# First stage with token rows spread by DMA, values in 16 columns and feed-forward ahead of the rotation; attention's tail with five score banks

**Profiler page.** One profiled execution on the slowest core, in us unless ns is written; L12 is line 12 of the kernel. 1 busy time (PEld: TensorE's weight loads), 2 busy tenths in 40 slices (PEclk: granted clock), 3 DMA queues, 4 the chain that ended last, 5 costly groups with the idle time before them and its releaser, 6 DMA issues. The chain is left out here.

```text
span 985.5 us, 25281 instructions
## 1 busy us (share of the span) xinstructions
PE 862.6 (88%) x9414; PEld 461.0 (47%) x9414; DVE 801.8 (81%) x1697; ACT 726.1 (74%) x1493; POOL 290.6 (29%) x329
## 2 busy tenths in 40 slices
PE   3999999999999999999899899898999999899960
PEld 3666533333333333333334776543444444377750
DVE  6665899999999999999842664599999999847885
ACT  2656438888888888888876555688999999867741
POOL 4866311111111000000003676501444442014560
PEclk9999959999999999999989899879999999989985
DMA  5579681644445353330007778595544442556717
GB/s 170 200 262 338 253 210 50 209 101 113 113 102 120 86 124 77 75 67 23 14 8 185 234 243 247 138 232 117 119 110 91 99 80 47 136 187 185 225 75 255
DMA packets 119385, 140.92 MB, mean 143 GB/s; under 512 B 20109, under 2 KB 82138, under 8 KB 118624
## 3 DMA queue, kind: packets, MB, share of 16 engines
q1 hardware_dynamic: 113888, 127.45, 47.5%
q0 software_dynamic: 5376, 11.85, 4.1%
HBM read 77.63 MB, written 63.25 MB: 143 GB/s over the span
## 5 line engine op out<-in xcount | busy, mean ns | idle before, releaser
L974 ACT ACTIVATE probsB<-psB 128x512 f32<-128x512 f32 (+2 forms) x640 | 310.1, 565 | 75.9 <-PE psB L1029 49.3
L174 DVE TENSOR_REDUCE mxB<-psB 128x1 f32<-128x512 f32 x428 | 245.9, 642 | 9.2 <-PE psB L151 8.1
L1022 PE MATMUL psB<-q_groups,k_groups 64*128 64x512 bf16 (+3 forms) x768 | 206.4, 332 | 17.1 <-DVE mxB L174 8.3
L151 PE MATMUL psB<-k_groups,q_groups 64*128 64x512 bf16 (+2 forms) x740 | 205.6, 338 | 1.8 <-PEq L408 1.8
L1050 PE MATMUL psB<-probsB,vB 128*32 128x512 f32 (+3 forms) x1536 | 165.8, 504 | 0.7 <-ACT probsB L974 0.5
L1862 ACT ACTIVATE psD<-psD 128x896 f32<-128x896 f32 (+2 forms) x192 | 153.5, 800 | 9.2 <-PE psD L1916 8.7
L1022 PEld LDWEIGHTS psB<-q_groups,k_groups 64*128 64x128 bf16 x768 | 67.8, 94 | 162.7 <-ACT probsB L974 140.2
L1791 DVE TENSOR_REDUCE sumsD<-psD 128x1 f32<-128x128 f32 (+3 forms) x256 | 113.3, 482 | 7.0 <-PE psD L1939 4.9
L1916 PE MATMUL psD<-k_groups,q_groups 64*128 64x512 bf16 (+3 forms) x384 | 103.3, 343 | 14.1 <-ACT psD L1862 3.4
L174 DVE TENSOR_REDUCE mx2B<-psB 128x2 f32<-128x256 f32 (+3 forms) x188 | 102.6, 596 | 11.0 <-PE psB L158 9.5
L1029 PE MATMUL psB<-hide_laterB,chooseB 64*128 64x64 bf16 (+1 forms) x1024 | 109.8, 205 | 0.0
(11 more groups left out here) (240 smaller groups left out, 1552.5 us busy)
## 6 DMA issues: line engine op xcount, KB each, us to landing
v<-vaugA SPq DMA_DIRECT2D x4, 2048.0 KB, 8.8
vB<-v SPq DMA_DIRECT2D x16, 512.0 KB
q_groups<-q SPq DMA_DIRECT2D x32, 200.0 KB
k_groups<-k SPq DMA_DIRECT2D x32, 200.0 KB
back<-emptyB POOLq DMA_DIRECT2D x16, 256.0 KB, 3.8
q<-hiA SPq DMA_DIRECT2D x12, 256.0 KB, 6.5
k<-hiA SPq DMA_DIRECT2D x12, 256.0 KB, 5.8
q_groups<-q SPq DMA_DIRECT2D x32, 96.0 KB
```

The costliest lines, as they stand in the source:

```text
L151: ins = nc.tensor.matmul(bank[:, to:to + w], self.q[r, s, a, t * P:t * P + P], self.k[r, s, a, HALF * c:HALF * c + w], start=True, stop=(c ...
L174: return nc.vector.tensor_reduce(dst, src, AX.X, ALU.max)
L974: nc.scalar.activation(probs[:, n % DEEP, 0:w], st[n % BANKS][:, 0:w], ACT.Exp, scale=DH ** -0.5).then_inc(exp_done, 1)
L1022: ins = nc.tensor.matmul(bank[:, to:to + w], k[half[r], s, hq // 2, jt * P:jt * P + P], q[half[r], s, hq // 2, i0:i0 + w], start=True, sto ...
```

**Timings so far.**

| what | value |
|---|---|
| median of 3 runs | 987.8 us |
| the profiled execution, its own time | 987.3 us |
| its span in the profile | 985.5 us |
| busy: PE / DVE / ACT / POOL | 862.6 / 801.8 / 726.1 / 290.6 us |
| first stage | 0 to about 120 us |
| attention | about 120 to 532 us |
| store of 256 KB, `q<-hiA`, issue to landing, median | 6.5 us |
| store of values, `v<-vaugA`, 4 of 2048 KB | 8.8 us |
| load of values, `vB<-v`, 16 of 512 KB | no time shown |

**Computes.**

```python
xn = layernorm(x)                                  # (4, 1024, 128)
Q, K, V = rope(xn @ Wq.T), rope(xn @ Wk.T), xn @ Wv.T   # 16 heads of 8
s = softmax_causal(Q @ K.T / sqrt(8)) @ V @ Wo.T

lt = xn[:, 1:17]                                   # tokens 1..16
even, odd = lt[:, ::2], lt[:, 1::2]                # 8 rows each
m1 = (even[:, :4, :, None] * odd[:, :4, None, :]).reshape(4, 512, 128)
m2 = (even[:, 4:, :, None] * odd[:, 4:, None, :]).reshape(4, 128, 512)
h = gelu(xn @ W1.T + scale * xn @ m1.T + b1)       # m1, m2 of each sequence
g = silu(h @ W2.T + scale * h @ m2.T + b2)
x = x + s * g
```

**Modification.**

- `outer`, its one-hot constant `pick` (512 KB) and its PSUM reads are gone. ScalarE instead issues two transfers for each sequence: the eight rows of `xn` to a DRAM scratch `first` as soon as the first two token tiles are normalised, and `first` back to all 128 partitions (512 KB in SBUF). `weights` reads SBUF.
- The values' blocks have 16 columns instead of 32, in SBUF, in DRAM and in the load. The matmul still reads 32 columns, so half of its output rows aren't used.
- For sequence 0: `weights` comes ahead of `rope` on VectorE, the first four feed-forward matmuls come ahead of `project(0, 1)` on TensorE, and gelu comes ahead of the first bf16 copy on ScalarE. A tiny gelu at the start loads its table early.
- In attention, the last 52 of 640 score units (from unit 28 of group 14) use a ring of five banks, two of them from the maxima; `turn_over` for group 15 is at unit 28 of group 14 instead of unit 24.

```diff
-        pick = m.sb("pickA", [P, 8, P])
+        first = m.sb("firstA", [P, 8 * D])
-        vaug = m.sb("vaugA", [P, 2, NT, H, VW])
+        vaug = m.sb("vaugA", [P, 2, NT, H, VC])          # VC = 16, VW = 32
...
                 def weights(b):
-                    dve.wait_ge(outer_done, b + 1)
+                    dve.wait_ge(first_moved, 32 * (b + 1))
...
-                        V.scalar_tensor_tensor(w1e[:, c], ps[:, 0, c], odd[:, j:j + 1], w1[:, c], ALU.mult, ALU.add)
+                        V.scalar_tensor_tensor(w1e[:, c], first[:, c], odd[:, j:j + 1], w1[:, c], ALU.mult, ALU.add)
...
-                    rope(b, 0)
                     if b == 0:
                         weights(b)
+                    rope(b, 0)
...
                 def normalise(b):
...
+                        if t == 1:
+                            act.wait_ge(xn_ready, NT * b + 1)
+                            act.dma_start(A["first"][b].rearrange("o (j c) -> (o j) c", c=D), xn[1:17:2, 0, :]).then_inc(first_moved, 16)
+
+                def spread_first(b):
+                    act.wait_ge(first_moved, 32 * b + 16)
+                    if b:
+                        act.wait_ge(w_ready, b)
+                    act.dma_start(first[:, :], A["first"][b].broadcast_to((P, 8 * D))).then_inc(first_moved, 16)
...
+                act.wait_ge(ready, 1)
+                nc.scalar.activation(warm[:, :], eps[:, :], ACT.Gelu)
                 normalise(0)
+                spread_first(0)
                 columns(0)
...
                     keep_v(b)
+                    gelu(b, 0)
                     if b == 0:
                         first_part(0, 0)
-                    gelu(b, 0)
                     if b + 1 < B:
                         normalise(b + 1)
                         columns(b + 1)
                     first_part(b, 1)
                     second_part(b, 0)
+                    if b + 1 < B:
+                        spread_first(b + 1)
                     second_part(b, 1)
                     gelu(b, 1)
...
-                def outer(b):
-                    for j in range(8):
-                        ins = nc.tensor.matmul(ps[:, j // 4, (j % 4) * P:(j % 4) * P + P], pick[:, j, :], xn[:, 0, :],
-                                               start=True, stop=True)
-                    ins.then_inc(outer_done, 1)
...
                 def feed_forward(b, half):
...
+                    if b == half == 0:
+                        pe.wait_ge(terms_ready, 1)
+                        project(0, 1)
                     pe.wait_ge(v_kept, 2 * b + half + 1)
...
                 turn_rows(0)
-                outer(0)
                 pe.wait_ge(xnT_ready, 2)
                 project(0, 0)
                 values(0)
-                pe.wait_ge(terms_ready, 1)
-                project(0, 1)
                 for b in range(B):
                     pe.wait_ge(w_ready, b + 1)
                     feed_forward(b, 0)
                     if b + 1 < B:
                         pe.wait_ge(terms_ready, 2 * b + 2)
                         turn_rows(b + 1)
-                        outer(b + 1)
                         pe.wait_ge(xnT_ready, 2 * b + 4)
                         project(b + 1, 0)
...
+    LATE = 28
+    WIDER = UNITS * (NQ - 2) + LATE
+    ring_of = lambda n: (0, 1, 2)[n % BANKS] if n < WIDER else (0, 1, 2, 3, 4)[(n - WIDER) % 5]
+    readers = [max((p + 1 for p in range(max(0, n - 5), n) if ring_of(p) == ring_of(n)), default=0) for n in range(UNITS * NQ)]
...
-        st = [ps[:, RING + i, :] for i in range(BANKS)]
+        st = [ps[:, i, :] for i in (4, 5, 6, 2, 3)]
...
-        v = m.sb("vB", [P, QUADS, NT, 4 * VW])
+        v = m.sb("vB", [P, QUADS, NT * 4 * VC + VW - VC])
...
-                    if n >= BANKS:
-                        pe.wait_ge(exp_done, n - BANKS + 1)
-                    bank = st[n % BANKS]
+                    if readers[n]:
+                        pe.wait_ge(exp_done, readers[n])
+                    elif n >= WIDER:
+                        pe.wait_ge(max_read, len(order))
+                    bank = st[ring_of(n)]
...
-                        if todo and todo[0][1] is None:
+                        if todo and todo[0][1] is None and (x < NQ - 2 or e == LATE):
                             turn_over(todo.pop(0)[0])
-                        if todo:
+                        if todo and todo[0][1] is not None:
                             both.append(for_maximum(*todo.pop(0)))
```

More of the change, by code:

```diff
@@ L37 @@
 VW = 32
+VC = 2 * DH
 AUG = 48
@@ L373, in project_and_ffn @@
         scale = m.sb("scaleA", [P, 1])
-        pick = m.sb("pickA", [P, 8, P])
+        first = m.sb("firstA", [P, 8 * D])
         eps, power = m.sb("epsA", [P, NT]), m.sb("powA", [P, NT])
+        warm = m.sb("warmA", [P, NT])
         x = m.sb("xA", [P, NT, D])
@@ L394, in project_and_ffn @@
         projected, v_done, v_kept = m.sem("projectedA"), m.sem("v_doneA"), m.sem("v_keptA")
-        outer_done, odd_ready, w_ready = m.sem("outer_doneA"), m.sem("odd_readyA"), m.sem("w_readyA")
+        first_moved, odd_ready, w_ready = m.sem("first_movedA"), m.sem("odd_readyA"), m.sem("w_readyA")
         terms_ready, roped_ready = m.sem("terms_readyA"), m.sem("roped_readyA")
@@ L402, in project_and_ffn @@
         early_banks = [ps[:, i, :] for i in (0, 1, 4, 5)]
-        consts = [(ident, A["ident"]), (w_proj, A["w_proj0"]), (pick, A["pick"]), (cos, A["cos0"]), (sin, A["sin0"]),
+        consts = [(ident, A["ident"]), (w_proj, A["w_proj0"]), (cos, A["cos0"]), (sin, A["sin0"]),
                   (w1, A["w1T"]), (w2, A["w2T"]), (b1, A["b1c"])]
@@ L493, in weights @@
                         c = slice(j * P, j * P + P)
-                        V.scalar_tensor_tensor(w1e[:, c], ps[:, 0, c], odd[:, j:j + 1], w1[:, c], ALU.mult, ALU.add)
+                        V.scalar_tensor_tensor(w1e[:, c], first[:, c], odd[:, j:j + 1], w1[:, c], ALU.mult, ALU.add)
                     for j in range(4):
                         o = slice(j * 32, j * 32 + 32)
-                        ins = V.scalar_tensor_tensor(w2e[:, :, o], ps[:, 1, j * P:j * P + P].rearrange("p (r q) -> p q r", q=FC),
+                        ins = V.scalar_tensor_tensor(w2e[:, :, o], first[:, HALF + j * P:HALF + j * P + P].rearrange("p (r q) -> p q r", q=FC),
                                                      odd[:, 4 + j:5 + j], w2[:, :, o], ALU.mult, ALU.add)
@@ L753, in offset @@
         return heads.index(hq) * w
+    LATE = 28
+    WIDER = UNITS * (NQ - 2) + LATE
+    ring_of = lambda n: (0, 1, 2)[n % BANKS] if n < WIDER else (0, 1, 2, 3, 4)[(n - WIDER) % 5]
+    readers = [max((p + 1 for p in range(max(0, n - 5), n) if ring_of(p) == ring_of(n)), default=0) for n in range(UNITS * NQ)]
+    assert WIDER % BANKS == 0 and max(n for n, (x, _) in enumerate(stream(NQ - 2))) < WIDER - UNITS * (NQ - 2)
     def read_up_to(n):
@@ L793, in load_values @@
                     b, s = divmod(x, QUADS)
-                    sp.dma_start(v[:, s, :, :], A["v0"][b].rearrange("p (t f) -> p t f", t=NT)[
-                        :, :, s * 4 * VW:(s + 1) * 4 * VW]).then_inc(in_loaded[s], 16)
+                    sp.dma_start(v[:, s, 0:NT * 4 * VC].rearrange("p (t f) -> p t f", t=NT), A["v0"][b].rearrange(
+                        "p (t f) -> p t f", t=NT)[:, :, s * 4 * VC:(s + 1) * 4 * VC]).then_inc(in_loaded[s], 16)
                 def place(x):
@@ L942, in _ @@
                 kept_until.wait_rows(pool)
+                nc.gpsimd.memset(v[:, :, NT * 4 * VC:], 0.0).then_inc(loaded, 1)
                 for x in range(NQ):
@@ L973, in _ @@
                         act.wait_ge(st_done, n + 1)
-                        nc.scalar.activation(probs[:, n % DEEP, 0:w], st[n % BANKS][:, 0:w], ACT.Exp,
+                        nc.scalar.activation(probs[:, n % DEEP, 0:w], st[ring_of(n)][:, 0:w], ACT.Exp,
                                              scale=DH ** -0.5).then_inc(exp_done, 1)
@@ L992, in turn_over @@
                     pe.wait_ge(split, 4 * (x + 1))
-                    pe.wait_ge(loaded, 16)
+                    pe.wait_ge(loaded, 16 + 1)
                     nc.tensor.transpose(mxb[n % RING][0:64, 0:P], parts[:, x % 2, :, :].rearrange("p a r -> p (a r)"),
@@ L1049, in products @@
                         to = offset(heads, hq, w)
-                        ins = nc.tensor.matmul(pv[VW * hq:VW * hq + VW, HALF - w:HALF], v[:, s, jt, VW * hq:VW * hq + VW],
+                        ins = nc.tensor.matmul(pv[VW * hq:VW * hq + VW, HALF - w:HALF], v[:, s, VC * (4 * jt + hq):VC * (4 * jt + hq) + VW],
                                                probs[:, (UNITS * x + at) % DEEP, to:to + w], start=(jt == 0),
@@ L2380, in constants @@
     p = np.arange(P)
-    pick = np.zeros((P, 8, P))
-    for j in range(8):
-        pick[2 * j + 1, j, :] = 1.0
     row = p[:, None, None] % ROWS + ROWS * np.arange(2)[None, :, None]
@@ L2394, in constants @@
```

(3 more changed lines are left out.)

**Predicted.** The prediction took TensorE to bound the first stage and ScalarE to be the natural limit in attention's tail. Its terms 6 + 4 + 5.5 + 0.3, about 16 us, gave 972 us, range 963 to 980 us.

**Effect.** About level: a run takes 0.43% less time than it did.

The changed kernel takes 981.7 us (median of 12 runs, 978.0 to 983.9), the kernel before 986.9 us (median of 12 beside them, 978.2 to 991.3). The ratio is 0.9957, with a 95% interval from 0.9938 to 0.9976: faster by 0.4%, 4 to 5 us, where 16 us had been forecast. The profiled execution took 980.6 us, its span is 978.8 us.

What follows compares the result with a forecast made beforehand.

Steps and rivals of the forecast that it cites:

- TensorE is the bound, so the spreading matmuls' 6 us come off: First stage, sequences 1 to 3: row-spreading matmuls, about 2.2 us each on TensorE's path, would vanish, taking 6 us off.
- Net, 4 us: Opening, sequence 0: TensorE's first feed-forward would start near 20.5 instead of 26.94 us, the second projection filling a gap; 4 us.
- I count half, 5 to 6 us: Attention's tail, 490 to 532 us: later turn-over and five banks recover half of roughly 10 us of ScalarE idle time.
- 0 to 1 us: Halved values: fewer bytes in transfer queues at 0.97 share around 80 us, but TensorE isn't waiting on them; 0 to 1 us.
- The rival that was named: First stage: broadcast queues behind stores, weights stall TensorE 4 to 6 us per sequence, ending near 992 us; slower given 0.04.

**Why the prediction was wrong.**

The prediction was 972 us with a range of 963 to 980; the changed kernel takes 981.7 and the kernel before 986.9 us. The direction was right, by the tail's gain and not by the first stage's; the size was not. The measured outcome has one main cause: the gain is attention's tail alone, and the first stage, from which 10 us had been expected, gave nothing and lost some. The matmuls that were taken off TensorE lay in the shadow of a chain over the other engines, and VectorE's weights now collide with GpSimd. With the tail's change alone the kernel took 977.6 against 987.3 us (9.7 us less); with the first stage's change and the narrower values alone 989.2 against 985.6 us (3.6 us more). The two sum to 6.1 us less; 5.2 us less was measured by the medians, 4.2 by the ratio.

The profiled executions, one of each kernel, split the time as follows. "Tail alone" is the kernel before with the late turn-over and the five banks, "turn-over alone" the same with three banks throughout, "first stage alone" the changed kernel with the old tail. Times are in us; the ends of the stretches are the start of the first stage's last bias add, attention's first copy of its outputs, its copy for group 13, its last copy, and the end of the span:

| stretch | before | changed | tail alone | turn-over alone | first stage alone |
|---|---|---|---|---|---|
| first stage | 120.0 | 122.6 | 120.7 | 120.0 | 121.8 |
| to attention's first copy | 48.5 | 46.9 | 49.5 | 48.8 | 46.9 |
| to group 13's copy | 311.1 | 312.0 | 312.0 | 311.4 | 312.3 |
| to the last copy (the tail) | 52.4 | 44.1 | 44.1 | 47.4 | 53.6 |
| behind attention | 453.5 | 453.2 | 448.4 | 450.5 | 453.7 |

Of the changed kernel's 6.7 us by its trace, the tail gave 8.3 and attention's start 1.6; the first stage took 2.6 and the middle of attention 0.9. The last row belongs to code that no version changed, and it differs by up to 5.3 us, as much as the whole measured gain. So of the 9.7 us of the tail's change alone about 8.3 stand in the tail, and a size that is taken from whole times below can hold a few microseconds that don't stem from the stage it is named after.

- **"TensorE is the bound, so the spreading matmuls' 6 us come off": wrong, the step that failed first.** A busy share of 95% was read as a limit. The 6 us themselves were about right in size, as each of sequences 1 to 3 spent 1.95 us on these matmuls and sequence 0 took 2.90 of the 8.7; that nothing overlaps them doesn't follow from a row whose 0.0 is TensorE's idle time. Behind each sequence's transposes runs a chain over three engines: ScalarE copies the transposed rows, then rounds `roped` to its first bf16 part, GpSimd subtracts, ScalarE rounds the remainder, and only then come the gelus, for which TensorE's feed-forward waits, as it has two PSUM banks to fill. From the start of the transposes to the first gelu it is 5.98 us before (58.56 to 64.54) and 6.00 us after (57.95 to 63.95). The spreading matmuls, 1.95 us, ran inside that chain. Without them TensorE idles 0.73 us for the transposed rows and 1.27 instead of 0.46 us for a gelu. With them put back for sequences 1 to 3, and everything else of the change kept, it was 23.56 us from one sequence's feed-forward to the next's, as in the kernel before and as without them when the rows were copied into PSUM. The chain is read from the waits; no run shortened it.
- **A price that the prediction left out: VectorE collides with GpSimd.** `weights` used to read the spread rows from PSUM; now both its tensors are in SBUF, and in sequences 1 to 3 two of its eight operations last 1.25 us each, about as long as each of GpSimd's two subtractions beside them (2.42 us together). The eight took 2.3 us and now take 4.3; as they are the last thing ahead of a feed-forward, TensorE waits 1.8, 1.8 and 1.6 us for them. Copying the rows into PSUM, the kernel took 976.1 against 987.3 us for the kernel before; making GpSimd wait for the weights, with the rows left in SBUF, 978.1 against 985.6 us. Set beside 981.7 against 986.9 us, that is 6.1 and 2.4 us gained; the first stage ended 3.7 and 4.9 us earlier. In the changed kernel the three sequences lost 2.0, 2.1 and 1.2 us against the kernel before, 5.3 in all, more than the opening had gained. This agrees with the Trainium skill, "SBUF — State Buffer", section "SBUF: two separate sides": VectorE and GpSimd share a pair of ports there, and of an operation of VectorE with two SBUF inputs and one of GpSimd that reads SBUF, whichever starts first holds it to its end while the other blocks.
- **"Net, 4 us" at the opening: right where it was measured, but not carried on.** I had the first feed-forward near 20.5 us, and it starts at 21.19; the broadcast was put at 17 to 18 us, and the weights start at 17.55. The transposes of sequence 1 start 4.0 us early, but they then find rows that aren't normalised: ScalarE had waited 1.37 us for GpSimd's deviation, and its last row tile is done at 32.9 instead of 35.0 us. At the end of that feed-forward 2.7 us are left (44.80 against 47.49), and the first collision takes 2.0 of them. The granted clock was 0.63 from 34 to 38 us there; with GpSimd made to wait it stayed at 1.00 in the same place, and the feed-forward ended at 44.74 us all the same.
- **"I count half, 5 to 6 us" for the tail: the mechanism was right, the term too small.** Against 5.5 us in the sum, the tail, from group 13's copy of its outputs to the last one, went from 52.4 to 44.1 us, 8.3 less. The turn-over is worth more than the banks: with it moved alone the tail took 47.4 us and the kernel 980.8 against 987.3, with the banks too 44.1 and 977.6. TensorE's wait of 2.94 us for GpSimd became 0.80 us for ScalarE, and the clock, at its lower level (1.2 GHz) from 495 to 500 us before, is at its full one (2.4 GHz) after. ScalarE's idle time from 490 us to its last copy had been put at 10 us; it was 12.5 and became 5.7. So more than half of it went, in spite of the layer norm's chain between the last group's units, which was to keep the rest.
- **"0 to 1 us" for the halved values, 0.3 in the sum: too small, as far as the traces tell.** From the first stage's last bias add to attention's first copy it is 46.9 to 47.2 us in the five kernels with 256 KB value loads and 48.5 to 49.5 in the three with 512 KB. TensorE's weight load for the first scores waits 0.6 to 0.9 us for the first row maxima's transfer in the former, 1.7 to 2.9 in the latter. The values' loads are issued just ahead of that transfer. The five share the rest of the first stage's change too, and no run narrowed the values alone, so this cause is likely and not shown.
- **The rival that was named, each sequence's broadcast queued behind the stores, did not come.** The only wait for the broadcast rows is 1.67 us in sequence 0, where it had been counted.

What is left open is the stretch behind attention. There the changed kernel and three other versions have a wait that is up to 3.7 us longer than in the kernel before, told in the last section. The kernel before takes as long there without it (453.5 against 453.2 us), so the wait doesn't explain the difference between the two.

**What to carry to other kernels.**

A busy share near one doesn't make an engine the bound. Before taking work off it, measure the chain over the other engines that spans the same stretch (here 6.0 us from transposes to gelu), and count only what is left over. When an operand moves from PSUM to SBUF, look at what GpSimd runs at that moment: the price was not a slower operation but two held for 1.25 us each, at the one place where TensorE waited. And where a row shows an engine standing for a short cross-engine sequence, as at the turn-over, moving the consumer a few units later can be worth more than the wait itself (5.0 us against 2.94 here).

**What the runs showed of the hardware.**

VectorE's operations with both tensors in SBUF were held only while GpSimd's subtraction ran, and each for one whole GpSimd operation: 1.25 us against 0.34 to 0.44 us with GpSimd still. GpSimd's two took 2.42 us instead of 2.27.

At the start of the retention TensorE waits for a load of 512 KB (`vD`). The timeline of the changed kernel there, and of the kernel before:

```profile
632.85 1.08 PE L1973 MATMUL psD<-keptD,vD 128*32 128x128 f32 x16 [4.48 <-issue]
```

```profile
635.81 1.08 PE L1955 MATMUL psD<-keptD,vD 128*32 128x128 f32 x16 [0.79 <-issue]
```

In the four kernels that send the rows by transfer for all sequences (the changed one, the PSUM copies, the first stage alone, GpSimd made to wait) the slowest `vD` load lands 8.4 to 9.1 us after its issue; in the runs with the tail alone, the turn-over alone and the matmuls it took 5.4 to 5.6 us at most, and in the kernel before the matmul that needs it starts 5.4 us after it. In the same four, and in no other, a packet of the instruction queue q8 falls 1 to 2 us behind the issue of that load. The DMA view of the changed kernel for that microsecond (queue, kind: packets, MB, share of 16 engines):

```profile
q1 hardware_dynamic: 181, 0.23, 85.7%
q8 instruction: 1, 0.02, 10.2%
```

From attention's last copy to the end it takes 453.0 to 453.7 us in these four, 448.4 to 450.5 in the three with the tail alone, the turn-over alone and the matmuls, and 453.5 in the kernel before, which has neither the packet nor the long wait.

So a changed count of instructions in the first stage may have moved a load of code between the parts of that transfer. The two go together in eight kernels of eight, but no run moved the one alone, so this is not shown to be the cause. The Trainium skill, "Runtime: NRT & Kernel Launch", section "Instruction fetch mechanics", has engines refill their instruction memory in blocks of 16 KiB by transfers and calls the cost mostly hidden; the one packet of 0.02 MB here fits the size, and no run here shows what it cost.
